# V projected with stationary weights in 68 units, and the kernel's two ends reordered, in a gated attention block

## What was changed

In 68 of the 128 units (most of groups 1 to 3), V is made with W_V of one head as the loaded weights and the 512 tokens of a batch moving, so it comes out turned. VectorE transposes its 32 x 32 blocks from PSUM into `v_raw`, which shares the place of the output bias; SyncE stores it to DRAM and loads the four blocks of partitions back; in the next unit ScalarE and VectorE make the high and low parts from there. The output bias is loaded again when a group opens. Besides, the bias transpose at the start comes behind the first projection, with more warm-up matmuls ahead; at the end, the last unit's scores come before the output tiles of the unit before it, with the last weighted V in the PSUM of the scores, and VectorE's work there is reordered.

```diff
+        v_raw = bO_all[:].rearrange("p (a t c) -> p a t c", a=QB, t=TT)
...
+        last_z_ps = scores_ps[:, 0:SEQ]
+        last_z_blocks = last_z_ps.rearrange("p (i a c) -> p a i c", a=QB, c=B)
+        last_pT_hi, last_pT_lo = (x[:].rearrange("p k t -> p (k t)")[:, 0:QB * PT_SPLIT * B].rearrange("p (a c) -> p a c", a=QB)
+                                  for x in (xT_hi, xT_lo))
+        last_pT_last = half_y[:, 0:P].rearrange("p (a c) -> p a c", a=QB)
...
+        def v_is_turned(n, k):
+
+            if not isinstance(n, int):
+                return True
+            n, k = n + k // 4, k % 4
+            m = n % HP
+            return n >= HP and (m == 1 and k >= 2 or 2 <= m < HP - 1 or n == PAIRS - 1 and k < 2)
+
+        def v_count(n, k):
+
+            per_group = 4 * (HP - 2) - 2
+            if not isinstance(n, int):
+                return n * 4 + (k - 1 + (GROUPS - 2) * per_group - 4 * ((GROUPS - 1) * HP + 1))
+            n, k = n + k // 4, k % 4
+            return (n // HP - 1) * per_group + (n % HP - 1) * 4 + k - 1
+
...
+            def turn_v(n, k):
+
+                count = held(sp, v_count(n, k))
+                wait_apart(sp, v_turned, count)
+                sp.dma_start(v_rows, v_raw.rearrange("p a t c -> p (a t c)")).then_inc(v_stored, 16)
+                wait_apart(sp, v_stored, count * 16)
+                for q in range(QB):
+                    rows = v_rows.rearrange("(a k) (b c) -> k a b c", a=QB, b=QB)[:, :, q, :]
+                    sp.dma_start(v_raw[q * B:(q + 1) * B].rearrange("p a t c -> p (a t c)"), rows).then_inc(v_loaded, 16)
+
+            def load_out_bias():
+                sp.dma_start(bO_all[:], bass.AP(b_O.tensor, b_O.offset, [[0, P], [1, D]])).then_inc(bcast_loaded, 16)
...
                 for k in range(4):
+                    if v_is_turned(n, k - 1) and not (last and k == 3):
+                        turn_v(n, k - 1)
                     if not (last and k == 3):
                         turn(n, k)
+                    if isinstance(n, int) and n % HP == HP - 1 and HP < n and not last and k == 1:
+                        sp.wait_ge(v_lo_done, n * 4 + 2)
+                        load_out_bias()
...
+            def project_v_turned(b, h):
+
+                for kt in range(KT):
+                    tokens = slice(b * SEQ, (b + 1) * SEQ)
+                    last = product(q_ps[:], wv_hi[:, kt, h, :], wv_lo[:, kt, h, :],
+                                   xT_hi[:, kt, tokens], xT_lo[:, kt, tokens], kt == 0, kt == KT - 1)
+                last.then_inc(v_made, 1)
+
...
-            pe.wait_ge(bias_loaded, 48)
-            nc.tensor.transpose(z_ps[:, 0:3 * HEADS], bias_rows[0:3 * HEADS, :], ident[0:3 * HEADS, 0:3 * HEADS]).then_inc(bias_turned, 1)
-            keep_warm(5)
+            keep_warm(16)
             pe.wait_ge(xT_lo_done, TT)
             pe.wait_ge(wqk_lo_done, 1)
             project_qk(0, 0, 0)
+            pe.wait_ge(bias_loaded, 48)
+            nc.tensor.transpose(z_ps[:, 0:3 * HEADS], bias_rows[0:3 * HEADS, :], ident[0:3 * HEADS, 0:3 * HEADS]).then_inc(bias_turned, 1)
             project_qk(1, 0, 0)
...
+                    if v_is_turned(n, k - 1):
+                        pe.wait_ge(v_turned, v_count(n, k - 1))
+                    else:
                         pe.wait_ge(v_lo_done, 1 if first and k == 0 else n * 4 + 2 + k)
-                        project_qk(0, nh, nb)
+                    project_qk(0, nh, nb)
...
+                    if last and k == 2:
+                        pe.wait_ge(max_done, (u + 1) * TT)
+                        scores(u + 1)
+                    if not (last and k == 2):
...
-                        project_v(1 if k < 2 else 0, h, z_ps if first and k == 0 else q_ps)
+                        if v_is_turned(n, k):
+                            project_v_turned(1 if k < 2 else 0, h)
+                        else:
+                            project_v(1 if k < 2 else 0, h, z_ps if first and k == 0 else q_ps)
                     if h == 0 and not (first and k == 0):
                         out_tiles()
+                    if last and k == 2:
+                        for t in range(2, TT):
+                            project_out(0, t, n * 8 + 1 + t)
 
...
+            weigh_v(4 * n - 2, 1, 0, (n - 1) * 4 + 4)
+            weigh_v(4 * n - 1, 1, 1, (n - 1) * 4 + 4, last_z_blocks, (last_pT_hi, last_pT_lo, last_pT_last))
             pe.wait_ge(z_lo_done, 4 * n - 1)
-            for t in (2, 3):
-                project_last_out(t, 0)
-            weigh_v(4 * n - 1, 1, 1, (n - 1) * 4 + 4)
-            for t in range(2):
-                pe.wait_ge(acc_done, n * 8 - 5 + t)
+            for t in range(TT):
+                if t < 2:
+                    pe.wait_ge(acc_done, n * 8 - 5 + t)
                 project_last_out(t, 0)
             for t in range(TT):
...
+
+            def split_turned_v(n, k):
+
+                b, h = 0 if k in (0, 3) else 1, (k + 1) % 2
+                act.wait_ge(v_loaded, v_count(n, k - 1) * (16 * QB))
+                nc.scalar.activation(v_last[:, b, h * E:(h + 1) * E].rearrange("p (a c) -> p a c", a=QB), v_raw[:, :, TT - 1, :], ACT.Copy)
+                nc.scalar.activation(v_hi[:, b, :, h * E:(h + 1) * E].rearrange("p t (a c) -> p t a c", a=QB),
+                                     v_raw.rearrange("p a t c -> p t a c"), ACT.Copy).then_inc(v_hi_done, 1)
 
...
+                    if v_is_turned(n, k - 1):
+                        split_turned_v(n, k)
...
+            exponentials(u)
+            scale(u)
+            split_turned(u - 1)
+            act.wait_ge(gate_done, TILES)
...
+            def turn_v(n, k):
+
+                u = n * 4 + k
+                dve.wait_ge(v_made, u + 3)
+                dve.wait_ge(v_lo_done, u + 2)
+                nc.vector.transpose(v_raw.rearrange("p q t c -> p t q c"),
+                                    q_ps[:].rearrange("p (t q c) -> p t q c", q=QB, c=B)).then_inc(v_turned, 1)
+
+            def rest_turned_v(n, k):
+
+                u, b, h = n * 4 + k, 0 if k in (0, 3) else 1, (k + 1) % 2
+                dve.wait_ge(v_hi_done, u + 2)
+                hi, lo = (v[:, b, :, h * E:(h + 1) * E].rearrange("p t (a c) -> p t a c", a=QB) for v in (v_hi, v_lo))
+                nc.vector.tensor_tensor(lo, v_raw.rearrange("p a t c -> p t a c"), hi.bitcast(F32), ALU.subtract).then_inc(v_lo_done, 1)
+
...
+                    dve.wait_ge(bcast_loaded, 32 + 16 * (group - 1))
...
+                    if last and k == 2:
+                        gate_sum(TT + 2)
+                    invert(u)
...
+                    if v_is_turned(n, k - 1):
+                        rest_turned_v(n, k)
...
-                    if not (last and k >= 2):
+                    if v_is_turned(n, k) and not (last and k >= 2):
+                        turn_v(n, k)
+                    elif not (last and k >= 2):
                         rest_v(1 if k < 2 else 0, h, n * 4 + 3 + k, z_ps if begin else q_ps)
...
+            u, made = PAIRS * 4 - 1, PAIRS * 8 - 8
+            least_of(u)
+            add_out(0, made + 1, None)
+            invert(u)
+            add_out(1, made + 2, None)
+            gate_sum(TT + 3)
+            add_out(2, made + 3, None)
+            rest_turned(u - 1)
+            add_out(3, made + 4, None)
```

More of the change, by code:

```diff
@@ L81, in attention_gated_ffn @@
     turned_rows = nc.dram_tensor("turned_rows", [P, QB * PT_BLOCKS * B], F32).ap()
+    v_rows = nc.dram_tensor("v_rows", [P, SEQ], F32).ap()
     with ExitStack() as ctx:
@@ L175, in attention_gated_ffn @@
         ffn_quant, ffn_turned, ffn_w_ready = sem("ffn_quant"), sem("ffn_turned"), sem("ffn_w_ready")
+        batch_gated = sem("batch_gated")
+        v_turned, v_stored, v_loaded = sem("v_turned"), sem("v_stored"), sem("v_loaded")
         first_sums, last_sums, last_stored = sem("first_sums"), sem("last_sums"), sem("last_stored")
@@ L460, in turn_last_probs, with weigh_v @@
                     last.then_inc(pT_made, 1)
-            def weigh_v(u, b, h, v_count):
+            def weigh_v(u, b, h, v_count, blocks=z_blocks, parts=(pT_hi, pT_lo, pT_last)):
                 pe.wait_ge(pT_lo_done, u * 2 + 2)
                 pe.wait_ge(v_lo_done, v_count)
-                if not (isinstance(u, int) and u == 0):
+                if not (isinstance(u, int) and (u == 0 or u == PAIRS * 4 - 1)):
                     pe.wait_ge(z_lo_done, u)
@@ L469, in weigh_v, with project_out @@
                     right_hi, right_lo = (p[:, :, PT_AT[j] * B:PT_AT[j + 1] * B].rearrange("p a (i c) -> p a i c", c=B)
-                                          for p in (pT_hi, pT_lo))
-                    product(z_blocks[:, :, j:, :], v_hi[:, b, j, h * E:(h + 1) * E], v_lo[:, b, j, h * E:(h + 1) * E],
+                                          for p in parts[0:2])
+                    product(blocks[:, :, j:, :], v_hi[:, b, j, h * E:(h + 1) * E], v_lo[:, b, j, h * E:(h + 1) * E],
                             right_hi, right_lo, j == 0, False)
```

(101 more changed lines are left out.)

## The computation

```python
xn = layernorm(x)                                   # x: 8 x 512 x 512
q = einsum('bpd,hde->bphe', xn, W_Q) + b_Q          # 16 heads of 128; k and v likewise
scores = where(causal, einsum('bqhe,bkhe->bhqk', q, k) / sqrt(128), -100000)
attn = softmax(scores)
z = einsum('bkhe,bhqk->bqhe', v, attn)
s = einsum('bqhe,hed->bqd', z, W_O) + b_O
g = silu(ffn(xn))                                   # 512 x 512, both operands rounded to fp8 and back
out = x + s * g
```

## Where the time went without the edit

| what | measured |
|---|---|
| time, median of 3 runs | 1942.92 us (1942.88 to 1943.24) |
| profiled execution: its own time / its span | 1945.14 us / 1943.3 us |
| busy: TensorE / VectorE / ScalarE / GpSimd | 99% / 75% / 66% / 22% |
| VectorE transposes of the probabilities (128 and 256 columns) | mean 373 ns, 762 of them |
| turned blocks to DRAM, and back (to landing) | 2.9 us, 3.2 us |
| DMA queue of SyncE, share of the 16 engines' span | 45.8% |
| granted TensorE clock of the span, mean | 0.997 |

### One profiled run, no edit

One profiled execution on the slowest core, in us unless ns is written; L12 is line 12 of the kernel. 1 busy time (PEld: TensorE's weight loads), 2 busy tenths in 40 slices (PEclk: granted clock), 3 DMA queues, 4 the chain that ended last, 5 costly groups with the idle time before them and its releaser, 6 DMA issues.

```text
span 1943.3 us, 32013 instructions
## 1 busy us (share of the span) xinstructions
PE 1925.0 (99%) x10696; PEld 1684.9 (87%) x10728; DVE 1466.1 (75%) x3414; ACT 1283.6 (66%) x2975; POOL 421.9 (22%) x247
## 2 busy tenths in 40 slices
PE   8999999999999999999999999999999999999998
PEld 7888888888888888888888888888888888888886
DVE  6888988788776767777787667777777776676776
ACT  5777756666666666666776666666676666666664
POOL 1111112211532211122261221111235112211113
PEclk9999999999999999999999999999999999999999
DMA  6545355454654344453555543454546454433432
GB/s 190 182 141 166 108 177 157 119 156 149 190 172 147 117 120 143 147 161 114 164 167 175 155 125 109 142 152 147 153 146 180 135 160 136 126 103 116 138 103 97
DMA packets 223930, 281.01 MB, mean 145 GB/s; under 512 B 15488, under 2 KB 185008, under 8 KB 223792
## 3 DMA queue, kind: packets, MB, share of 16 engines
q1 hardware_dynamic: 219632, 265.64, 45.8%
q0 software_dynamic: 4160, 13.63, 2.1%
HBM read 181.30 MB, written 97.91 MB: 144 GB/s over the span
## 4 chain that ended last, share of the span: by engine, by line
PE 96%; DVE 1%; DMA 1%; ACT 1%; SPq 1%; issue 0%; DVEq 0%; ACTq 0%
PE q_ps L412 12%; PE q_ps L413 12%; PE q_ps L414 12%; PE k_ps L412 6%; PE k_ps L413 6%; PE o_ps L412 6%; PE k_ps L414 6%; PE o_ps L413 6%; PE o_ps L414 6%; PE z_ps L414 4%; PE z_ps L412 4%; PE z_ps L413 4%; PE scores_ps L412 3%; PE scores_ps L414 3%; PE scores_ps L413 3%; PE z_ps L473 1%
## 5 line engine op out<-in xcount | busy, mean ns | idle before, releaser
L724 ACT ACTIVATE probs<-probs,least 128x128 f32<-128x128 f32 (+3 forms) x512 | 282.7, 553 | 224.7 <-DVE least L1241 222.5
L412 PE MATMUL q_ps<-wv_hi,xT_hi 128*128 128x256 f32 x1008 | 294.6, 292 | 0.0
L414 PE MATMUL q_ps<-wv_hi,xT_lo 128*128 128x256 f32 x1008 | 284.4, 282 | 0.0
L413 PE MATMUL q_ps<-wv_lo,xT_hi 128*128 128x256 f32 x1008 | 284.4, 282 | 0.0
L807 POOL TENSOR_TENSOR wo_lo<-raw_qk,wo_hi 128x1024 fp32r<-128x1024 f32 x32 | 76.9, 2403 | 922.6 <-ACT wo_hi L636 797.1
L807 POOL TENSOR_TENSOR wqk_lo<-raw_qk,wqk_hi 128x1024 fp32r<-128x1024 f32 x64 | 160.3, 2505 | 506.5 <-ACT wqk_hi L628 497.8
L741 ACT ACTIVATE probs<-probs,rowinv 128x128 f32<-128x128 f32 (+3 forms) x512 | 245.0, 555 | 0.2 <-DVE rowinv L1253 0.2
L1194 DVE TENSOR_TENSOR pT_lo<-turned,pT_hi 128x512 fp32r<-128x512 f32 x254 | 187.0, 768 | 76.3 <-ACT pT_hi L706 76.3
L1214 DVE STREAM_TRANSPOSE turned<-probs 128x128 f32<-128x128 f32 x762 | 241.2, 373 | 0.6 <-ACT probs L741 0.5
L1241 DVE CUSTOM_DVE_ANT_0 probs<-scores_ps,mask 128x128 f32<-128x128 f32 (+3 forms) x512 | 224.0, 487 | 6.6 <-issue 0.2
L412 PE MATMUL q_ps<-xT_hi,wqk_hi 128*128 128x512 f32 x512 | 208.0, 406 | 0.2 <-DVE v_lo L1019 0.2
(11 more groups left out here) (166 smaller groups left out, 4504.2 us busy)
## 6 DMA issues: line engine op xcount, KB each, us to landing
turned_rows<-turned SPq DMA_DIRECT2D x127, 640.0 KB, 2.9
turned<-turned_rows SPq DMA_DIRECT2D x508, 160.0 KB, 3.2
raw_qk<-in_L_attn_W_Q_dram SPq DMA_DIRECT2D x64, 256.0 KB, 3.9
raw_qk<-in_L_attn_W_K_dram SPq DMA_DIRECT2D x64, 256.0 KB, 4.4
raw_v<-in_L_attn_W_V_dram SPq DMA_DIRECT2D x32, 512.0 KB, 5.6
raw_qk<-in_L_attn_W_O_dram SPq DMA_DIRECT2D x32, 512.0 KB, 5.1
xn<-in_L_attn_x_dram SPq DMA_DIRECT2D x9, 1024.0 KB, 8.2
gate<-in_L_attn_x_dram SPq DMA_DIRECT2D x6, 1024.0 KB, 8.7
```

Source lines behind the costliest of these rows:

```text
L412: nc.tensor.matmul(ps, left_hi, right_hi, start=first, stop=False, skip_group_check=True)
L413: nc.tensor.matmul(ps, left_hi, right_lo, start=False, stop=False, skip_group_check=True)
L414: return nc.tensor.matmul(ps, left_lo, right_hi, start=False, stop=last, skip_group_check=True)
L724: e = nc.scalar.activation(probs[:, cols], probs[:, cols], ACT.Exp, bias=least[:, i:i + 1], scale=-1.0, accum_out=rowsum[:, i:i + 1])
```

## A guess before measuring

The prediction took TensorE to bound the kernel where the change acts and summed 1942.9 - 10 (V's instructions) - 3 (end) - 2 (start) = 1928 us. It forecast 1928.5 us, range 1924 to 1935.

## Measured

The edit cost 2.3% of the run time.

The changed kernel takes 1986.82 us in the median of 5 runs (1982.6 to 1991.15), against 1942.88 us before: ratio 1.023, with an interval of 1.0219 to 1.024. It is slower by some 44 us. The profiled execution, the fastest of the five (1982.6 us), has a span of 1980.8 us, 37.5 us more than the one before.

What follows compares the result with a forecast made beforehand.

Steps and rivals of the forecast that it cites:

- TensorE bounds the kernel and the other engines have room in their busy time: Where the change acts: TensorE busy 99% of the span, 96% of the chain; VectorE at 75%, ScalarE at 66%.
- stays hidden: V's transpose and DRAM trip (about 3 + 3 us plus issue) cost nothing, as V is weighed over 14 us later.
- The slower outcome: VectorE's or SyncE's queue holds TensorE 0.4 us a unit: 27 us lost against 15 won, 1955 us; chance 0.04.
- The saving of half the instructions: V units: same columns in half the instructions, 2.72 for 2.87 us, saving 0.15 us each, 10 us for 68 units.
- The start, 2 us: Kernel start: 2.7 us bias wait gives way to 11 more warm-up products, first projection may run faster; 2 us saved.
- The end, 3 us: Last unit's scores move forward: the 2.3 us wait for pT_lo mostly goes, with some slowed products behind; 3 us saved.

## Afterwards

### Why the prediction was wrong

The forecast was 1928.5 us, 14 us faster; the kernel takes 1986.82 us, 44 us slower. The main cause is the order of SyncE's queue: in eight units V's new trip through DRAM stands behind the trip of x for the next group (its own store to DRAM and loads back) and three weight loads, comes back 5.3 to 7.2 us late, and holds ScalarE, VectorE and TensorE in turn. With x's trip issued from ScalarE's queue, and all else as in the change, the kernel took 1939.66 us.

- **TensorE bounds the kernel and the other engines have room in their busy time: right for the kernel before.** The step that failed is the one drawn from it, that the trip through DRAM "stays hidden" because V is weighed more than a unit later. The deadline is not when V is weighed. ScalarE and VectorE take V at a fixed place of their queues, about 10 us behind the scores' start; where V isn't there, everything behind it waits, the next Q's bank of PSUM among it. And SyncE's load was counted for an ordinary unit, two trips in 14 us. In the last unit of pairs 3 to 6 of groups 1 and 2 there are three, and weight loads. Those eight stalls cost 43.3 us in the unit lengths of the two traces, 30.4 us of it waiting of TensorE; behind six of the eight waits the granted clock was 0.50 to 0.78 for some 2.5 to 3.5 us.
- **The slower outcome had been named with the right queue, and the wrong spread.** It assumed that the queues of VectorE or SyncE hold TensorE 0.4 us in every unit, which gives 1955 us. In truth 58 undisturbed units are shorter, and eight lose 3.2 to 7.7 us each. The mean of SyncE's work was no guide; the fullest unit decided.
- **The saving of half the instructions: right in kind, too large.** 0.15 us a unit was forecast, 10 us in all; the 58 undisturbed units gained 0.111 us each (6.4 us). The products start 0.232 us apart where 0.227 us was assumed from K's. And the first product of V, behind an f32 product, was priced like the others: it held 0.20 us with 256 columns, and holds 0.31 us with 512.
- **The saving without the stalls: small.** With x's trip on ScalarE's queue the stalls were gone and all 68 units still turned, and the kernel was 2 us faster than before (1939.66 against 1941.73 us in the same series; ratio 0.999, 0.9981 to 1.0), not 14 us. In its trace 64 of the turned units are shorter by 7.0 us in all, and the unit k = 1 of the third pair of each group is longer by 1.1, 1.4 and 1.8 us, where V's trip stands behind weight loads and 1 MB of x.
- **The start, 2 us: seen in the trace, not in the times.** The first scores come 2.3 us earlier. But with the start and the end of the change alone, and no V turned, the kernel took 1942.11 us, ratio 1.0001 (0.9991 to 1.0011).
- **The end, 3 us: not had.** From the last unit but one to the end the changed kernel's trace is 1.6 us longer than before. The 2.3 us wait for pT_lo that was to go shrank to 1.3 us, and the short waits beside it, 0.6 us before, came to 1.6 us. Besides, VectorE's work there met GpSimd's: the difference of the last turned V took 2.73 us beside it, with 0.69 us usual, and TensorE waited 1.8 us. Which of the two begins first is a matter of 0.2 us: in the kernel with x's trip on ScalarE's queue VectorE began 0.1 us ahead of GpSimd and took 0.68 us, and the same stretch was 1.0 us shorter than before; with no V turned it was 0.8 us shorter. Even so it is not 3 us.
- **What the stalls were not.** The bytes alone did not make them: with the same bytes and x's trip on ScalarE's queue the DMA engines had a share of 0.61 over 50 us, more than the 0.48 of the stalled stretch, and TensorE ran through. Neither is it the form of V: with 16 units of the pairs in which x travels made in the old way and 52 still turned the kernel took 1943.11 us. And putting x's trip behind V's on the same queue gave 1964.74 us, because the probabilities' trip was then late; with the weights behind V's trip, 1977.09 us, for the same reason.

The Trainium skill, "DMA: Bandwidth & Descriptors", section "Issuing engines are not separate DMA queues", says that starting DMAs on several engines at once saves only the sequencer's time to start them. Here the time of SyncE's sequencer for x's trip was 6.1 us (739.01 to 745.08), most of it the wait for the store to land, and giving it to ScalarE was worth 47 us; the starting alone of the five DMAs (0.37 and 1.73 us) would be 17 us for the eight trips. The measured saving is much larger, since a wait for the landing goes with them, and here the measurement decides.

It took both, x's trip and the weights, to make V that late. At the eight places ScalarE waited for V 5.3 to 7.2 us each in the changed kernel (48.2 us in all). It waited 1.3 to 3.3 us (17.0 us) where x's trip alone stood ahead of V and the weights came behind, and 0.8 to 2.0 us (11.2 us) where the weights alone stood ahead and x's trip was on ScalarE's queue.

### What to carry to other kernels

A new round trip on a queue that waits for landings has to be fitted to the fullest unit, not to the mean one: list what the queue does in every kind of unit, with its waits, and find the place where the consumer's own queue takes the data. When a trip comes late, reordering the same queue hands the delay to the next trip; another engine's queue takes the wait off it. A saving of 0.1 us in each of seventy units is gone with a single stall of 7 us.

### What was not expected of the hardware

After a wait of 5.04 us TensorE came back at half pace: in the stretch from 761.5 to 765 us the granted clock was 0.50, that is 1.2 GHz, the products started 0.43 us apart, and from 765.86 us on they were at 0.23 us again. A stall of 5 us cost about 7 us. Not every stall did so: behind two of the eight waits, of 2.95 and 3.24 us, the granted clock of the next 2.5 us was 1.00, and little more than the wait was lost.

A subtraction by VectorE that now reads V and its high part from SBUF, and no longer from PSUM, took 2.73 us once in place of 0.69 us, while GpSimd subtracted weights. In the kernel before, 59 of the 126 subtractions that read V from PSUM ran beside one of GpSimd, and none took more than 0.69 us. The two engines' timelines at the end of the changed kernel:

```profile
1940.93 2.73 DVE L1112 TENSOR_TENSOR v_lo<-bO_all,v_hi 128x512 fp32r<-128x512 f32 x1
...
1940.73 2.38 POOL L884 TENSOR_TENSOR wo_lo<-raw_qk,wo_hi 128x1024 fp32r<-128x1024 f32 x1 [33.03 <-ACT wo_hi L689]
```

VectorE's instruction ends 0.55 us after GpSimd's, as if it had begun when GpSimd was done. This agrees with the Trainium skill, "SBUF — State Buffer", section "SBUF: two separate sides", by which a VectorE operation with two SBUF inputs and a GpSimd operation that reads SBUF exclude each other at a shared port pair, and the one that starts first keeps it. In the kernel with x's trip on ScalarE's queue VectorE began first, and GpSimd's instruction took 2.85 us in place of 2.38 us.
